# First attention's memory: the queries' retrieval behind the update, and two buffers for the memory's copy

### What does this kernel compute?

```python
def step(carry, seg):
    mem, z = carry
    qq, kk, vv = seg
    sigma_q = jax.nn.elu(qq) + 1.0
    scores = jnp.einsum('bhsk,bhtk->bhst', qq, kk) / scale
    scores = jnp.where(causal_mask, scores, -jnp.inf)
    att_dot = jax.nn.softmax(scores, axis=-1) @ vv
    att_mem = sigma_q @ mem / (sigma_q @ z)
    sigma_k = jax.nn.elu(kk) + 1.0
    delta = vv - sigma_k @ mem / (sigma_k @ z)
    mem_new = mem + jnp.einsum('bhsk,bhsv->bhkv', sigma_k, delta)
    z_new = z + sigma_k.sum(axis=-2, keepdims=True).transpose(0, 1, 3, 2)
    att = beta * att_mem + (1.0 - beta) * att_dot
    out = att.reshape(Bsz, SEG, H * DV) @ Wo
    return ((mem_new, z_new), out)
```

### What does the change do?

TensorE's retrieval of a segment keeps only the keys' look-up. The queries' look-up of the same segment is issued behind the update of the memory, and so behind the first part of the work beside the segment. The memory's copy gets two buffers, taken in turn, so that ScalarE can write the new copy while the queries still read the old one. VectorE's program is unchanged, and so is the arithmetic.

```diff
--- before.py
+++ after.py
@@ -704,7 +704,7 @@
         red = ph.sb("red", [P, 2, NSEG])
         ps = ph.sb("ps", [P, 2, NSEG, SEG], F16)
         ptb = ph.sb("ptb", [P, 2, NSEG, P], F16)
-        ms = ph.sb("ms", [P, 2, PAIRS, DH + 2])
+        ms = ph.sb("ms", [P, 2, 2, PAIRS, DH + 2])
         ms0 = ph.sb("ms0", [P, DH + 2])
         ms0h = ph.sb("ms0h", [P, DH + 2], F16)
         dd = ph.sb("dd", [P, PAIRS, DH + 2])
@@ -981,22 +981,25 @@
                                           skip_group_check=True)
                     else:
                         pe.wait_ge(m["ms_r"], u.n * 7 + j)
-                    for kind, out, full in ((1, numk, "nk_full"), (0, numq, "nq_full")):
-                        if kind and j == NSEG - 1:
-                            continue
-                        if kind == 0 and u.n + j:
-                            pe.wait_ge(m["am_r"], u.n * NSEG + j)
-                        for h in range(PAIRS):
-                            for c in range(2):
-                                last = pe.matmul(out[HALF[c], h, 0:DH + 1], sg[:, u.par, kind, h, j, c, :],
-                                                 ms[:, c, h, 0:DH + 1] if j else ms0[:, 0:DH + 1],
-                                                 start=h == 0, stop=h == PAIRS - 1, skip_group_check=True)
-                        last.then_inc(m[full], 1)
+                    if j < NSEG - 1:
+                        look_up(u, j, 1, numk).then_inc(m["nk_full"], 1)
+
+                def look_up(u, j, kind, out):
+                    for h in range(PAIRS):
+                        for c in range(2):
+                            last = pe.matmul(out[HALF[c], h, 0:DH + 1], sg[:, u.par, kind, h, j, c, :],
+                                             ms[:, (j - 1) % 2, c, h, 0:DH + 1] if j else ms0[:, 0:DH + 1],
+                                             start=h == 0, stop=h == PAIRS - 1, skip_group_check=True)
+                    return last
 
                 def update(u, j):
-
-                    if j == NSEG - 1:
-                        return
+                    if j < NSEG - 1:
+                        remember(u, j)
+                    if u.n + j:
+                        pe.wait_ge(m["am_r"], u.n * NSEG + j)
+                    look_up(u, j, 0, numq).then_inc(m["nq_full"], 1)
+
+                def remember(u, j):
                     if j == 0:
                         pe.wait_ge(m["skr_a"], u.n * 2 + 2)
                         pe.wait_ge(m["skr_d"], u.n * 2 + 2)
@@ -1115,7 +1118,9 @@
                     if j == NSEG - 1:
                         return
                     act.wait_ge(m["mem_full"], u.n * 7 + j + 1)
-                    act.activation(ms[:, :, :, 0:DH + 1], mem[:, :, :, 0:DH + 1], ACT.Copy).then_inc(m["ms_r"], 1)
+                    if u.n * NSEG + j > 1:
+                        act.wait_ge(m["nq_full"], u.n * NSEG + j)
+                    act.activation(ms[:, j % 2, :, :, 0:DH + 1], mem[:, :, :, 0:DH + 1], ACT.Copy).then_inc(m["ms_r"], 1)
 
                 def att_out(u, t):
 
```

### What does the profiler show before the change?

One profiled execution on the slowest core, in us unless ns is written; L12 is line 12 of the kernel. 1 busy time (PEld: TensorE's weight loads), 2 busy tenths in 40 slices (PEclk: granted clock), 3 DMA queues, 4 the chain that ended last, 5 costly groups with the idle time before them and its releaser, 6 DMA issues. The chain is left out here.

```text
span 1871.5 us, 38655 instructions
## 1 busy us (share of the span) xinstructions
PE 1462.6 (78%) x14359; PEld 990.2 (53%) x14359; DVE 1076.3 (58%) x2517; ACT 851.9 (46%) x1642; POOL 646.8 (35%) x530
## 2 busy tenths in 40 slices
PE   1699999999999999984149999999943666651893
PEld 1367777676777777763125555555622444431452
DVE  4466565656655566552755544555574777676336
ACT  5665555555555555641412232333334555554231
POOL 1454443444444333331399600000022444443601
PEclk9899999999999999997569999999975767665897
DMA  3100000000000000003022100000001000000101
GB/s 96 55 10 13 13 13 13 13 13 13 13 8 11 4 4 5 4 5 96 13 77 76 42 0 0 0 0 0 0 0 50 1 0 0 0 0 17 37 0 45
DMA packets 23520, 35.58 MB, mean 19 GB/s; under 512 B 4944, under 2 KB 18640, under 8 KB 23024
## 3 DMA queue, kind: packets, MB, share of 16 engines
q1 hardware_dynamic: 23408, 34.03, 6.0%
HBM read 29.82 MB, written 4.19 MB: 18 GB/s over the span
## 5 line engine op out<-in xcount | busy, mean ns | idle before, releaser
L854 PE MATMUL a_pj<-xt,a_w 128*128 128x512 f16 x768 | 190.8, 386 | 23.2 <-DMA a_beta<-betas 12.8
L420 PE MATMUL f_up<-xt,f_w 128*128 (+1 forms) x732 | 180.7, 384 | 17.9 <-POOL f_w L407 15.9
L1118 ACT ACTIVATE a_ms<-a_mem 128x516 f32<-128x516 f32 x112 | 67.3, 601 | 271.9 <-PE a_mem L1006 271.9
L274 POOL TENSOR_TENSOR x_sb<-x_sb,n_shift 128x1024 f32<-128x1024 f32 (+1 forms) x16 | 32.1, 2025 | 455.4 <-DVE n_shift L150 455.4
L420 PE MATMUL f_vp<-xt,f_w 128*128 (+1 forms) x732 | 179.7, 382 | 0.0
L420 PE MATMUL f_yp<-f_w,f_hh 128*128 (+1 forms) x960 | 164.0, 273 | 5.6 <-DVE f_hl L632 5.6
L522 ACT ACTIVATE f_hh<-f_hv 128x512 f16<-128x512 f32 x120 | 75.6, 630 | 165.9 <-DVE f_hv L625 145.0
L632 DVE TENSOR_TENSOR f_hl<-f_hv,f_hh 128x512 f16<-128x512 f32 x120 | 96.8, 806 | 86.3 <-ACT f_hh L522 86.3
L622 DVE TENSOR_TENSOR f_hv<-f_vp,f_sil 128x512 f32<-128x512 f32 x96 | 66.4, 692 | 130.9 <-ACT f_sil L517 130.9
L420 PE MATMUL f_yp<-f_w,f_hl 128*128 (+1 forms) x480 | 130.8, 273 | 0.0
L1233 DVE RECIPROCAL a_rdk<-a_numk 128x2 f32<-128x2 f32 x112 | 19.0, 170 | 190.7 <-PE a_numk L991 190.1
(11 more groups left out here) (212 smaller groups left out, 3562.3 us busy)
## 6 DMA issues: line engine op xcount, KB each, us to landing
f_wst<-w_ffn SPq DMA_DIRECT2D x30, 384.0 KB, 3.0
a_wst<-w_attn SPq DMA_DIRECT2D x24, 192.0 KB, 2.3
x_first<-x_turned SPq DMA_DIRECT2D x4, 512.0 KB, 5.4
a_at<-wo_attn SPq DMA_DIRECT2D x1, 2048.0 KB, 11.8
y_attn<-a_yst SPq DMA_DIRECT2D x128, 16.0 KB, 1.5
y<-y_attn SPq DMA_DIRECT2D x4, 512.0 KB, 7.1
x_sb<-x SPq DMA_DIRECT2D x4, 512.0 KB, 7.8
out<-x_sb SPq DMA_DIRECT2D x4, 512.0 KB, 3.0
```

Of the source, the lines that this page charges most:

```text
L420: last = pe.matmul(out, wa(i), xa(j), start=start and n == 0, stop=stop and n == 2, skip_group_check=True)
L854: last = pe.matmul(out, wa(i), xa(j), start=start and n == 0, stop=stop and n == 2, skip_group_check=True)
L1118: act.activation(ms[:, :, :, 0:DH + 1], mem[:, :, :, 0:DH + 1], ACT.Copy).then_inc(m["ms_r"], 1)
```

### How fast was the old version?

| | us |
|---|---|
| median of three runs | 1875.56 (1873.92 to 1877.24) |
| the profiled execution's own time | 1873.42 |
| its span | 1871.5 |
| busy: TensorE, VectorE, ScalarE, GpSimd | 1462.6, 1076.3, 851.9, 646.8 |

### Did it help?

Run time went up by 4.3%.

| | before | after |
|---|---|---|
| median, us | 1876.14 (4 runs) | 1955.95 (1952.3 to 1958.63, 4 runs) |
| ratio | | 1.0426 [1.0406, 1.0446] |
| span of the profiled execution | 1871.5 | 1956.7 |
| busy: TensorE, VectorE, ScalarE, GpSimd | 1462.6, 1076.3, 851.9, 646.8 | 1515.0, 1088.7, 853.9, 656.8 |

The change makes the kernel 80 us slower. The number of TensorE's instructions is the same, 14359, and yet its busy time grows by 52 us: part of them ran at the lower clock.

The account below looks back on a forecast made before the run. TensorE was taken to bound the stage; waits of 1.2 and 1.2 us in segments 6 and 7, 0.4 in segment 3, less 0.2, made 2.6 us in each of 15 rounds: 39 us, 1914 us, between 1894 and 1928 in 8 of 10 cases.

Parts of the forecast that it names:

- The bound: In first attention TensorE bounds the stage, busy 95 of a hundred microseconds; nearly all its idle time is one wait.
- its one wait in a round: Segment 7, second half of the attention product, waits 2.0 us for GpSimd's last low part of the values; grows about 1.2.
- The first link of VectorE's chain: Segment 6: update about 0.5 us earlier, retrieval ends behind it, so VectorE's row maximum comes 2.4 us later.
- the step on waits: Segment 6 into 7: late row maximum delays GpSimd's subtraction and low parts; TensorE's wait grows by about 1.2 us.
- The retrieval and its division ahead of the taking out of the product: Segment 7: retrieval behind the product, divided (about 0.8 us) before VectorE empties PSUM; key transposes slip another 1.2 us.
- Segments 0 to 5: Segment 3's product loses about 0.4 us; a wait of 0.2 us at the probabilities' transposes may go.
- The strongest way to the other side: State's copy 0.5 us sooner on ScalarE, GpSimd's low parts early, wait 0.5 shorter: 1868 us; faster by over 0.2%: 0.09.

### Why the prediction had the side right and less than half of the size

The change cost 80 us, from 1876 to 1956 (ratio 1.0426); 39 us, to 1914, had been forecast, in a range to 1928. A round below is the eight segments of one unit, some 50 us long; 15 of them count. The main cause is VectorE's fixed order in segments 6 and 7 together with the low clock that follows the wait it brings. VectorE divides each queries' retrieval at its old place in its program, so a later retrieval delays all that stands behind it. With the two retrievals put back in front of the update, in segments 6 and 7 alone, the kernel took 1892.6 us. With TensorE's order left as changed and only VectorE's two divisions moved behind the work that they held up, it took 1905.7 us: 50 of the 80 us came back with no matmul moved.

The loss in terms, from four kernels that stand between before and after, three of them with added matmuls that keep TensorE's clock up in its long wait:

| step | time, us | difference |
|---|---|---|
| before, work added in the wait | 1867.0 | |
| change, VectorE's divisions late, work added | 1892.1 | +25.0 |
| change as made, work added | 1924.8 | +32.7 |
| change as made | 1956.0 | +31.2 |
| less the low clock of the kernel before (1867.0 against 1874.1 beside it) | | -7.1 |

The differences add up to 1956.0 less 1874.1 us by their making, so the sum is no test of the parts. The kernel before took 1874.1 us beside the first two of these kernels, 1877.1 beside the third and 1876.1 beside the fourth, so a step from one group to the next is good to about 3 us: by the ratios to the kernel before beside each, VectorE's order is 30 us and not 33. At a full clock throughout, the change costs 58 us where 39 had been forecast; the low clock adds 24.

**The bound: right.** The prediction said that TensorE bounds the stage and that its one wait in a round is the place to look. TensorE went from 618.7 to 593.1 us busy in 650, and its long wait from 1.8 to 3.2 us. The wait was called nearly all of TensorE's idle time; in the kernel before it was 25 of the 34 us between 100 and 800 us, about three quarters.

**The first link of VectorE's chain: right in kind, too short, and this is the step on waits that failed.** The forecast let the update of segment 6 start 0.5 us earlier, as the retrieval ahead of it was gone. It did not: it starts 3.95 us behind the segment's keys' retrieval both before (423.53 from 419.58) and after (457.07 from 453.12). The scores that come next waited for ScalarE's copy of the transposed probabilities instead, 0.47 us on the weight loads, so what the move freed was lost at once. The kernel before shows how near that copy was: it ended at 420.41, and the scores started at 420.56. The reciprocal was 2.9 us later against that retrieval, not 2.4, the subtraction of the row maximum on GpSimd likewise, and the second half of the attention product, whose start is the end of TensorE's long wait, came 1.67 us later, not 1.2. The retrieval and its division ahead of the taking out of the product added 1.33 us at a full clock, where 1.2 had been forecast. At a full clock segments 6 and 7 therefore lost 3.0 us a round against the 2.4 forecast.

**Segments 0 to 5: 0.86 us a round and not 0.2.** The forecast had the product of segment 3, which waits for the row maximum, lose 0.4 us, and a wait at the probabilities' transposes give 0.2 back. Segment 3 lost 0.52 us; the others lost 0.34 together, 0.15 each in segments 0 and 4. The wait at the transposes did shrink, from 8.8 us in 30 stretches to 2.8 in 14 (100 to 860 us), and segment 1, where it stood, is the one that came out shorter (6.11 for 6.18 us). The term that the sum did not have is a gap: the weight loads of a projection stand 0.17 us idle behind a retrieval, and with keys and queries apart this happens twice in each of segments 0, 1, 3 and 4, 112 times between 100 and 860 us and no longer 57. Four gaps more a round are an estimated 0.7 us, which with 0.4 lost and 0.2 gained comes close to the 0.86 measured; no run took the gap away by itself.

**The step that was left out, and the larger miss: the clock.** The sum priced a longer wait by its length and everything behind it at full speed. In every round of the kernel after, TensorE sat idle for 3.2 us, the granted clock fell to 0.50 (1.2 GHz), and TensorE worked at half speed for the next 6 us. Twelve matmuls added in that wait, whose result nothing uses, took the time from 1956.0 to 1924.8 us, so this term is 31.2 us, or 2.1 a round; 24 us of it are additional, since the kernel before pays 7 itself, in some of its rounds. Of the some 41 us that the forecast fell short, these 24 are the greater part. The Trainium skill, "TensorE: Matmul & The Clock Gate", section "Part 1: The HAM clock gate", has the same two levels and says that an idle TensorE is throttled; by that the clock had to be asked for once a wait grew, and this trace agrees. The same section puts the slow start of the first matmuls below 1% of a typical kernel's span; this kernel pays again in each of 15 rounds, and the sum is 31.2 of 1956 us, 1.6%.

**The strongest way to the other side did not come.** It wanted GpSimd's low parts of the values 0.5 us early, for 1868 us. Even with VectorE's divisions out of the way they start 6.93 us behind the keys' retrieval of segment 6, 6.92 before: ScalarE's copies did not start sooner, as the update had not.

That ScalarE, VectorE and GpSimd take their work strictly in order is also what the Trainium skill says, "PSUM — Partial Sum Buffer", section "Engine vs sequencer instructions"; the row maximum that stands ready behind an idle VectorE (2.97 us before the reciprocal) is that rule in this trace.

Two things stay open. The two buffers were not run alone; they are in the kernel of 1892.6 us with everything else of segments 0 to 5. The trace shows no wait that they bring: ScalarE's copy of the memory in segment 6 starts 4.72 us behind the keys' retrieval in both kernels, and in the kernel after all its listed waits are for the update, none for the queries' retrieval. And of the 25 us that are left with late divisions and a full clock, 13 are the 0.86 us of segments 0 to 5 in 15 rounds and 11 the 0.71 us of segments 6 and 7, where the retrieval of segment 7, which used to fit into the wait, now stands behind the product; that split is from timelines, not from a run.

### What carries over to other kernels?

When a producer moves later in its own engine's order, look at the consumer's order too: the engine that waits for it holds up all that stands behind, and its work should move along. Check that the time freed ahead of the move is not taken at once by the next wait. And where a wait of TensorE grows by a microsecond, read the granted clock behind the longest waits of the trace before the sum is closed, for the stretch behind it may run at half speed.

### What did the runs show of the hardware?

Added matmuls whose result nobody uses made the kernel faster: 1924.8 for 1956.0 us in the kernel after, and 1867.0 for 1874.1 us in the kernel before. With the same idle stretch of TensorE, 1.8 us, the outcome differed between rounds of the kernel before: of the 14 rounds behind the first, six had the granted clock fall to 0.5 behind the wait, five more began while the clock was still low from the round ahead, and three had it at 1.00 throughout (48.6 us, against up to 49.8). With late divisions and an idle stretch of 1.9 us, 12 of the 14 rounds behind the first took 51.3 to 51.7 us and two took 50.2, the length that all rounds have once the wait is filled. Three windows of one of the kernel before's slower rounds, in which the wait had ended at 378.6:

```profile
378.00:380.00 2.00, 1.29 (x16) 1.05 (x16) 1.77 (x6) 0.07 (x1) 1.82 (x3) 1.00 0.00 0
380.00:382.00 2.00, 1.76 (x10) 1.70 (x11) 0.87 (x2) 0.53 (x1) 1.00 (x1) 0.62 0.00 0
382.00:384.00 2.00, 2.00 (x21) 1.75 (x18) 1.10 (x4) 1.18 (x3) 0.69 (x1) 0.53 0.00 0
```

The clock can fall when TensorE is at work again, so the row that shows the fall is not always the one beside the wait.
